# Node numbers put into the edge rows by GpSimd copies for all steps, in place of 4-byte DMAs

## The edit

`load_numbers`, a DMA on SyncE for steps 0 to 138, is gone. `set_numbers`, a copy on GpSimd, now sets the numbers of every step, one step ahead: it stands before the scatters of the step before, and waits until the rows that were in the slot have landed. A step's scatters wait for two transfers in place of three, and for the count of copies. GpSimd waits once for `row_base_ready` before the first copy.

```diff
-def load_numbers(m, sp, i):
-    u, first = i % KRING, STREAMS - columns(i)
-    sp.dma_start(m["ring"][:, u, first:STREAMS, KEY_AT:KEY_AT + 1], m["sources"][:, i, first:STREAMS].rearrange("p (s a) -> p s a", a=1),
-                 allow_slow_non_contiguous=True).then_inc(m["rows_loaded"][u], 16)
+def set_numbers(m, pool, i):
+    v, at = i % KRING, STREAMS - columns(i)
+    need(pool, m["rows_sent"][v], sent_before(i))
+    pool.tensor_copy(m["ring"][:, v, at:STREAMS, KEY_AT:KEY_AT + 1], m["sources"][:, i, at:STREAMS].rearrange("p (s a) -> p s a", a=1)).then_inc(m["keys_ready"], 1)
...
 def scatter_rows(m, pool, i, paced):
-    for j in (i + 1,) if LATE <= i + 1 < STEPS else ():
-        ...
+    if i + 1 < STEPS:
+        set_numbers(m, pool, i + 1)
     pool.wait_ge(m["places_ready"], i + 1)
     if i < LATE:
-        pool.wait_ge(m["rows_loaded"][u], 48 * (i // KRING + 1))
+        pool.wait_ge(m["rows_loaded"][u], 32 * (i // KRING + 1))
     else:
         pool.wait_ge(m["late_loaded"][u], 32 * ((i - LATE) // KRING + 1))
-        pool.wait_ge(m["keys_ready"], i - LATE + 1)
+    pool.wait_ge(m["keys_ready"], i + 1)
...
     def sync(sp):
         for i in range(POOL_STEPS[0] + KRING):
             load_rows(m, sp, i, m["rows_loaded"])
-            if i == 0:
-                sp.wait_ge(m["ones_ready"], 1)
-            load_numbers(m, sp, i)
...
     def gpsimd(pool):
         pool.memset(m["ring"][:, :, :, ONE_AT:], 1.0).then_inc(m["ones_ready"], 1)
         pool.wait_ge(m["ones_ready"], 1)
+        pool.wait_ge(m["row_base_ready"], 1)
+        set_numbers(m, pool, 0)
...
             load_rows(m, sp, i, m["rows_loaded"])
-            load_numbers(m, sp, i)
...
-        for u in range(KRING):
-            dve.wait_ge(m["rows_loaded"][u], 48 * (SHIFT_STEPS // KRING + 1))
+        dve.wait_ge(m["keys_ready"], SHIFT_STEPS + 1)
...
-        for u in range(KRING):
-            act.wait_ge(m["rows_loaded"][u], 48 * (SHIFT_STEPS // KRING + 1))
+        act.wait_ge(m["keys_ready"], SHIFT_STEPS + 1)
```

More of the change, by code:

```diff
@@ L599, in scatter_rows @@
     u, first = i % KRING, STREAMS - columns(i)
-    for j in (i + 1,) if LATE <= i + 1 < STEPS else ():
-        v, at = j % KRING, STREAMS - columns(j)
-        need(pool, m["rows_sent"][v], sent_before(j))
-        pool.tensor_copy(m["ring"][:, v, at:STREAMS, KEY_AT:KEY_AT + 1], m["sources"][:, j, at:STREAMS].rearrange("p (s a) -> p s a", a=1)).then_inc(m["keys_ready"], 1)
+    if i + 1 < STEPS:
+        set_numbers(m, pool, i + 1)
     pool.wait_ge(m["places_ready"], i + 1)
     if i < LATE:
-        pool.wait_ge(m["rows_loaded"][u], 48 * (i // KRING + 1))
+        pool.wait_ge(m["rows_loaded"][u], 32 * (i // KRING + 1))
     else:
         pool.wait_ge(m["late_loaded"][u], 32 * ((i - LATE) // KRING + 1))
-        pool.wait_ge(m["keys_ready"], i - LATE + 1)
+    pool.wait_ge(m["keys_ready"], i + 1)
     for k in range(first, STREAMS):
```

## The computation

```python
edge_index = jnp.stack([src, dst])
h = relu(layernorm(x))
x = x + gcn(h, edge_index, ...)          # h[src] * norm, summed by dst, layernorm, relu
h = relu(layernorm(x))
q = (h @ Wq + bq)                        # 6250 nodes, 4 heads of 32
k = (edge_attr_128 @ Wk + bk)            # 206250 edges
v = (edge_attr_128_n2 @ Wv + bv)
score = einsum('ehd,ehd->eh', q[src], k) * scale
ex = exp(score - segment_max(score, src)[src])
agg = segment_sum(v * ex / segment_sum(ex, src)[src], src)
x = x + agg @ Wo + bo
```

## The kernel as it stood

| what | value |
|---|---|
| time, median of 3 runs | 3203.98 us (3201.07 to 3205.41) |
| span of the profiled execution | 3957.7 us |
| PE busy | 2767.7 us |
| DVE busy | 2395.6 us |
| ACT busy | 1877.8 us |
| GpSimd busy | 1943.5 us |
| indirect scatters of rows | 1612, 1087 ns each |

### One profiled run, no edit

How to read it: one execution, slowest core, us unless ns; L and a number is a source line. 1 busy time by engine, 2 the same in 40 slices (tenths; PEclk the granted TensorE clock), 3 DMA queues, 4 the chain that set the end, 5 groups by cost and what they waited for, 6 DMA issues and landing times.

```text
span 3957.7 us, 63127 instructions
## 1 busy us (share of the span) xinstructions
PE 2767.7 (70%) x20446; PEld 1988.9 (50%) x20446; DVE 2395.6 (61%) x4644; ACT 1877.8 (47%) x6123; POOL 1943.5 (49%) x1876
## 2 busy tenths in 40 slices
PE   3343566374756647565608572999999999999998
PEld 2112343142433324343305340777877777788888
DVE  7575688264745646565409880455555555688887
ACT  0232347263645546455408451455554455566664
POOL 5786606635444354454660475577777777100000
PEclk8555667687888878787859775999999999999999
DMA  3655513534343343433550596999999999777771
GB/s 118 197 163 157 154 34 98 172 92 140 102 132 110 100 136 109 125 120 106 160 158 1 175 282 206 316 342 347 357 341 339 339 345 341 232 222 222 222 222 58
DMA packets 551829, 751.11 MB, mean 190 GB/s; under 512 B 192202, under 2 KB 427806, under 8 KB 551498
## 3 DMA queue, kind: packets, MB, share of 16 engines
q1 hardware_dynamic: 422458, 439.00, 37.4%
q0 software_dynamic: 96160, 291.60, 19.9%
q10 hardware_dynamic: 32880, 16.39, 1.4%
HBM read 500.16 MB, written 246.06 MB: 189 GB/s over the span
## 4 chain that ended last, share of the span: by engine, by line
PE 54%; another core or an unknown queue 16%; DVE 10%; issue 9%; ACT 9%; DMA 0%; DVEq 0%; SPq 0%; ACTq 0%
PE bank L1622 10%; PE bank L1649 9%; PE bank L1045 9%; PE bank L1631 5%; PE bank L1026 5%; PE bank L1640 4%; PE bank L940 4%; ACT row_base L694 3%; ACT work L733 3%; PE bank L1616 2%; DVE parts L849 2%; PE bank L1997 1%; PE bank L987 1%; DVE qm L1341 1%
## 5 line engine op out<-in xcount | busy, mean ns | idle before, releaser
L615 POOL DMA_INDIRECT table_s<-ring,place x1612 | 1753.0, 1087 | 833.4 <-issue 452.1
L733 ACT CAST work<-bank 128x392 bf16<-128x392 f32 x784 | 361.3, 498 | 753.4 <-remote 508.2
L1026 PE MATMUL bank<-xres 128*128 128x98 bf16 x3136 | 263.8, 219 | 645.7 <-issue 320.5
L694 ACT ACTIVATE row_base<-row_base 128x196 f32<-128x196 f32 x1414 | 495.8, 355 | 195.0 <-DVE row_base L786 147.9
L786 DVE TENSOR_TENSOR row_base<-bank,among_all 128x784 f32<-128x784 f32 x202 | 196.1, 971 | 621.3 <-remote 346.2
L1026 PEld LDWEIGHTS bank<-xres 128*128 128x128 bf16 x3136 | 182.6, 103 | 737.3 <-issue 339.9
L1045 PE MATMUL bank<-parts,work 128*128 128x384 bf16 x2401 | 503.2, 368 | 0.0
L1684 ACT COPY exT<-bank 128x384 f32<-128x384 f32 x596 | 268.6, 483 | 452.9 <-PE bank L1640 219.9
L1622 PE MATMUL bank<-kT,G 128*128 128x512 f32 (+2 forms) x1192 | 477.1, 509 | 3.0 <-ACT kT L1677 2.5
L1649 PE MATMUL bank<-kv_rows,exT 128*128 128x129 f32 x3576 | 476.0, 279 | 0.5 <-issue 0.2
L1725 DVE TENSOR_REDUCE gmax<-bank 128x1 f32<-128x384 f32 (+1 forms) x400 | 301.1, 753 | 235.5 <-PE bank L1622 155.8
(11 more groups left out here) (299 smaller groups left out, 4088.9 us busy)
## 6 DMA issues: line engine op xcount, KB each, us to landing
kv_rows<-table_s SPq DMA_DIRECT2D x196, 816.0 KB
ring<-in_kv SPq DMA_DIRECT2D x278, 512.0 KB
kv_rows<-table_s SPq DMA_DIRECT2D x204, 408.0 KB, 4.0
ring<-in_kv POOLq DMA_DIRECT2D x124, 512.0 KB
table_s<-ring,place POOLq DMA_INDIRECT x1612
G<-G_dram SPq DMA_DIRECT2D x400, 64.0 KB
G_dram<-gst ACTq DMA_DIRECT2D x50, 256.0 KB
x_dram<-xres ACTq DMA_DIRECT2D x5, 640.0 KB
```

The source lines that it names most:

```text
L615: pool.indirect_dma_start(out=m["table_s"], out_offset=bass.IndirectOffsetOnAxis(ap=m["place"][0:n, i, k:k + 1], axis=0), in_=m["ring"][0: ...
L694: last = nc.scalar.activation(at, at, ACT.Identity, accum_out=m["place_f"][:, i % 2, h * STREAMS // 2 + k:h * STREAMS // 2 + k + 1])
L733: nc.scalar.copy(m["blocks"][:, t % 2, :, at:at + 4 * GN].rearrange("p h (g w) -> p g h w", w=GN), m["bank"][4 + e % 2][:, 0:4 * GW].rearr ...
L1026: last = pe.matmul(m["bank"][4 + e % 2][:, g * GW:(g + 1) * GW], m["hot_l"][:, k, x * 4 + g, :], m["hot_w"][:, k, x * 4 + g, :], start=(g ...
```

## On the chip

Slower: a run takes 0.66% more time than it did.

| kernel | time, median | range |
|---|---|---|
| before | 3203.47 us | 3201.07 to 3205.41 (4 runs) |
| after | 3222.8 us | 3221.03 to 3229.97 (4 runs) |

The ratio is 1.0066, with a 95% interval of 1.0052 to 1.008: slower by 19 us. The profiled execution of the kernel after has a span of 3228.2 us, close to its timed runs; that of the kernel before had 3957.7 us against 3204.

The account below looks back on a forecast made before the run. GpSimd was taken to pace the steps behind the sort, with idle time during it: +10 us of copies, less 3 us for the first step and half the rest if node arithmetic ends last, about +3: 3207 us, between 3182 and 3225.

Parts of the forecast that it names:

- the stretch behind the sort: Last 19 row steps after the sort, taken as paced by GpSimd: copies add +10 us, about +3 us after deductions.
- GpSimd had idle time in the sort: In the sort, GpSimd was ahead, idle 472.8 us for PE and 107.9 us for DVE; copies fill this, adding nothing.
- the half that was taken off for the node arithmetic: Behind the sort: half of what remains of +10 us after the 3 us deduction, taken off if node arithmetic ends last.
- The 3 us for the first step: First step after the sort no longer waits for its numbers: an estimated 3 us off the +10 us.
- What a copy costs: Each step behind the sort: copy of 0.224 us plus about 0.3 us of issue gap, 0.52 us on GpSimd.
- The prediction's way to the other side: Behind the sort, DMA engines hold scatters; 1,024 packets less a step save some 1.5 us, 3180 us; faster by over 0.2%: 0.32.

## Looking back

### Why the change made the kernel slower, and what the prediction had of it

The prediction gave 3207 us, between 3182 and 3225, and put much the same chance on faster, same and slower. The measured 3222.8 us lies inside, 2 us from the upper end, but that is luck: the sum was +3 us for the stretch behind the sort and nothing for the sort itself, and the sort brought 15 of the 19 us. Nothing in the prediction gives a reason for the range's upper end.

**The main cause.** From 87 us to the start of the attention at 1770 us, over half of the run, the kernel is paced by GpSimd, which issues 1,088 scatters (indirect DMAs of 128 rows) with 0.3 us between them. The change puts 136 copies into that row. With the copies for the early steps alone the kernel took 3219.14 us, with those behind the sort alone 3208.73 us, with all of them 3222.8 us, against 3203.8 us with none of them; and with the old DMAs kept and the copies added beside them, into a tile that nobody reads, it took 3222.8 us as well. The copies' own time on GpSimd is the whole loss.

**The claim that GpSimd had idle time in the sort was wrong.** The prediction let the copies of the first stage fill idle time of GpSimd, at no cost. That was read from an execution whose span was 754 us above the timed runs, where GpSimd waited 472.8 us for PE. In a profile of the same kernel with a span of 3201.9 us that wait is 1.2 us, and the others wait for GpSimd's gathered keys (ACT 28.1 us, PE's weight loads 15.9 us). The prediction had seen that the profile was stretched and drew the conclusion only for the stretch behind the sort. The early copies, put at nothing, cost 15.3 us: most of the 19.

**The stretch behind the sort was right in kind.** Its copies were put at +10 us, brought down to +3 for a first step that waits less and for node arithmetic that may end last. They cost 4.9 us. There the 22 copies sum to 8.9 us (0.40 us each, against the 0.22 us assumed), and the scatter did end last: the last store of the node stage landed at 1702.7 us, the attention began at 1770.2. So the half that was taken off for the node arithmetic had no ground in a timed run. The 3 us for the first step were an estimate without a row, and no run shows them: the scatters wait 7.6 us for node numbers brought by DMA, and 7.9 us for their row loads when no numbers are brought.

**What a copy costs was right in neither part, and too high in sum.** The prediction took 0.224 us from the late copies and added 0.3 us of issue gap, 0.52 us. The 0.224 us came from the stretched execution as well: in the other profile of the same kernel the late copies have a median of 0.879 us. No new gap arises: the idle time before the scatters fell by 19.6 us, since the copy lies partly in the gap that a scatter has anyway. A memset of 0.12 us in the same place cost nothing (3204.5 us). The copy itself was longer than assumed, 0.54 us in the mean: 76 of the 136 copies before the attention took 0.21 us and 60 took 0.95 us. And the scatters became 29.9 us shorter in sum. So 73.1 us of copies moved the start of the attention by 23.5 us in the profiles; the timed 19.3 us over 139 copies are 0.14 us each. An estimate of the parts, from these numbers: 136 unhindered copies of 0.21 us are 28.6 us, 9 us more than the gap took in; the other 44.5 us of copy time are waiting, 14.6 us more than the scatters were spared.

**Why the copies are long and the scatters got shorter.** Both, a copy and a scatter, wait while DVE runs an instruction with both inputs in SBUF: scatters that began beside one took 1.38 to 1.59 us in the mean, those beside a DVE instruction with an input in PSUM 0.97 to 0.98 us, copies 0.55 to 0.93 us against 0.21 us, and memsets, which read nothing, 0.12 to 0.13 us beside any. All 60 long copies ended just behind a DVE instruction, and 449 of 457 long scatters 0.82 to 0.88 us behind the one beside which they began. The Trainium skill says under "SBUF — State Buffer", section "Who interferes with whom", that a DVE instruction with two SBUF inputs contends with a GpSimd instruction that reads SBUF, not with one that only writes it; the traces agree, with the durations just given. The same section reports that such DVE instructions were not seen to stall DMAs that GpSimd issues; for the indirect scatters of this kernel the measurement says otherwise, 1.38 to 1.59 us against 0.97. From this follows a reading of the shorter scatters: DVE has the same instructions to run in both kernels, and what a copy sits out no scatter has to. It fits that leaving out the 63 late copies (48.2 us) made the late scatters 37.5 us longer. But the scatter right behind a copy is not the one that gains: the first scatter of a step took 1.16 us in the mean against 1.18 us before, 2.6 of the 29.9 us. How the rest comes to lie in the other seven isn't shown, and nothing was tested by changing DVE's instructions.

**The DMAs that were taken away.** The prediction's way to the other side was that the DMA engines hold the scatters where they are 0.91 busy, and that 1,024 packets less a step speed them up, to 3180 us. With neither DMAs nor copies the kernel took 3203.54 us, the time of the kernel before: the scatters had 1199 ns in the mean without the DMAs and 1200 ns with them. SyncE issues them and has time: it waits 1440 us for slots of `ring` to come free. That also says that no other way to set the numbers of the first 139 steps alone can beat the kernel before by more than the noise of 3 us; leaving out all numbers, late ones too, gave 2.7 us.

### What to carry to other kernels

Before you count on idle time that a profile shows, compare its span with the timed runs: where it is a quarter longer, as here, the idle time may not exist, and the engine that seems ahead may be the one that sets the pace. On an engine that issues back to back, price an added instruction by what it adds beyond the gap that is there anyway (nothing for 0.12 us, 0.14 us for the first copy a step, 0.27 us for the second), and look at what DVE runs beside it. Before you replace a transfer that looks wasteful, time the kernel without it: here 139 DMAs in 4-byte pieces, queued on an engine with time to spare, were worth nothing.

### What the runs showed of the hardware

- An indirect DMA of 128 rows takes 0.97 us on GpSimd, with a gap of 0.30 us before it, where DVE runs nothing or an instruction with an input in PSUM. Begun beside a DVE instruction with two SBUF inputs it took 1.38 to 1.59 us in the mean, and ended 0.82 to 0.88 us after that instruction (449 of the 457 that took over 1.1 us). Before the attention the mean was 1.200 us; over 1,091 scatters the excess over 0.97 us is an estimated 250 us of GpSimd's path, far more than the change moved. What of it another order of DVE's work would give back was not run.
- A copy of 128x8 floats on GpSimd takes 0.21 us, and 0.95 us in the mean where it waits for such a DVE instruction; a memset of the same size took 0.12 us (median of 139, one of them 0.84 us), and 139 of them cost the kernel nothing that can be measured (3204.5 us).
- 139 DMAs of 4 KB in 4-byte pieces on SyncE cost nothing that can be measured (ratio 0.9999 without them), although they move 142,336 pieces of 4 bytes. From 800 to 1200 us the DMA engines were 0.57 busy with them and 0.52 without them.
